# Interaction-network kernel: stack load first, longer warm-up, matmuls on zeros between groups 0 and 1, reordered high parts

### What is the reference?

```python
# x: (2048, 39, 16); W0: (1, 39*39, 128); W1: (1, 39*128, 128); all float32
x0 = xk = x
for W in (W0, W1):
    Hk, Hn = xk.shape[1], W.shape[-1]
    Wr = W.reshape(39, Hk, Hn)
    xk = jnp.einsum('bid,bjd,ijh->bhd', x0, xk, Wr)
    outs.append(xk)
y = jnp.sum(jnp.concatenate(outs, axis=1), axis=-1)   # (2048, 256)
```

### Which lines change?

The stack's load is issued ahead of the pick matrices' load. The warm-up has 9 matmuls on zeros in place of 7. The load of group 1's second x tile goes behind those of the first squares and of W0's full rows. TensorE runs 4 more matmuls on zeros, into `pg`, between groups 0 and 1. On ScalarE the squares of groups 0 and 1 go ahead of the high part (1, 1), and `x1_out(0)` ahead of (1, 2) and (1, 5). On VectorE the low part of W0's second piece goes ahead of product (1, 1).

```diff
-WARM = 7
+WARM = 9
+BRIDGE = 4
...
+            sp.dma_start(xst[:, :], xstack).then_inc(stack_in, 16)
             sp.dma_start(pick8[:, :, :], pick).then_inc(pick_in, 16)
-            sp.dma_start(xst[:, :], xstack).then_inc(stack_in, 16)
             load_w0(0)
             load_w0(1)
             load_x(1, 0)
-            load_x(1, 1)
             load_pair(0)
             load_w0_full(0)
+            load_x(1, 1)
             load_x(1, 2)
             load_x(1, 3)
...
             for g in range(NG):
+                if g == 1:
+
+                    for _ in range(BRIDGE):
+                        nc.tensor.matmul(pg[:, 1, :], zeros[:, 0:H], zeros[:, :], start=True, stop=True)
                 if g >= 2:
                     g_pair(g - 2, 0)
...
             high(1, 0)
+            squares_whole()
             high(1, 1)
-            squares_whole()
             high(1, 4)
+            x1_out(0)
             high(1, 2)
             high(1, 5)
-            x1_out(0)
             high(1, 3)
...
             w0_split_low(0)
             product(1, 0)
+            w0_split_low(1)
             product(1, 1)
-            w0_split_low(1)
             low(1, 0)
             product(1, 2)
```

### Where does the old version spend its time?

The page is one execution under the profiler, slowest core; times in us unless marked ns, Lnnn a source line. Parts: engine busy times, 40 slices in busy tenths (PEclk is TensorE's granted clock), DMA queues, the critical chain, the costliest instruction groups (busy, mean ns, idle before and its releaser), DMA issues.

```text
span 89.1 us, 1411 instructions; the slowest of 8 cores (86.2 to 89.1 us)
## 1 busy us (share of the span) xinstructions
PE 81.0 (91%) x438; PEld 59.8 (67%) x438; DVE 65.0 (73%) x92; ACT 60.9 (68%) x108; POOL 46.4 (52%) x42
## 2 busy tenths in 40 slices
PE   3949999739999998999999999999999999999960
PEld 3626334128757667687686776776776899999950
DVE  4235936989970999995999995995179969789700
ACT  5028354596909988978977986966995967677210
POOL 6050696799791799969858759632501730000000
PEclk9999999995799999999999999999999999999998
DMA  0879999999999999999999996011000010000001
GB/s 22 203 115 174 264 223 325 310 267 264 353 254 297 393 354 256 300 280 238 275 358 299 318 298 178 19 34 40 0 0 0 7 58 0 0 0 0 0 0 59
DMA packets 8252, 15.23 MB, mean 171 GB/s; under 512 B 1306, under 2 KB 3304, under 8 KB 8246
## 3 DMA queue, kind: packets, MB, share of 16 engines
q1 hardware_dynamic: 8246, 15.16, 60.2%
HBM read 14.89 MB, written 0.26 MB: 170 GB/s over the span
## 4 chain that ended last, share of the span: by engine, by line
PE 60%; DVE 11%; DMA 9%; issue 6%; SPq 5%; ACT 5%; DVEq 0%; ACTq 0%
PE acc L458 10%; DMA xo<-xop_dram 9%; PE pg L499 8%; PE acc L460 8%; PE acc L459 8%; PE acc L554 4%; PE acc L553 4%; PE acc L552 4%; PE turn L472 4%; DVE fl L752 3%; ACT fh L589 3%; DVE fp L746 2%; DVE gr L771 2%; PE acc L534 2%; PE acc L540 2%
## 5 line engine op out<-in xcount | busy, mean ns | idle before, releaser
L862 POOL TENSOR_TENSOR fl<-fs,fh 128x512 fp32r<-128x512 f32 x14 | 18.0, 1290 | 9.1 <-ACT fh L589 9.0
L458 PE MATMUL acc<-fh,w0h 128*128 128x512 f32 x42 | 19.0, 452 | 2.1 <-ACT x L615 1.9
L849 POOL TENSOR_TENSOR fs<-xo 128x512 f32<-128x512 f32 x14 | 17.9, 1282 | 1.6 <-DMA xo<-xop_dram 1.6
L752 DVE TENSOR_TENSOR fl<-fp,fh 128x512 fp32r<-128x512 f32 x21 | 14.3, 682 | 4.7 <-ACT fh L589 4.4
L460 PE MATMUL acc<-fl,w0h 128*128 128x512 f32 x42 | 17.0, 405 | 0.0
L459 PE MATMUL acc<-fh,w0l 128*128 128x512 f32 x42 | 17.0, 404 | 0.0
L746 DVE TENSOR_TENSOR fp<-xl,xo 128x512 f32<-128x512 f32 x21 | 14.1, 692 | 2.9 <-DMA xo<-xop_dram 2.6
L589 ACT ACTIVATE fh<-fp 128x512 fp32r<-128x512 f32 x21 | 12.6, 600 | 4.3 <-DVE fp L746 4.3
L458 PEld LDWEIGHTS acc<-fh,w0h 128*128 128x128 f32 x42 | 8.3, 198 | 6.1 <-ACT x L615 3.7
L499 PE MATMUL pg<-xbd,x1t 64*128 64x160 f32 x112 | 11.8, 321 | 0.4 <-DVE gr L771 0.4
L499 PEld LDWEIGHTS pg<-xbd,x1t 64*128 64x128 f32 x112 | 8.4, 186 | 5.3 <-issue 4.9
(11 more groups left out here) (78 smaller groups left out, 135.1 us busy)
## 6 DMA issues: line engine op xcount, KB each, us to landing
xo<-xop_dram SPq DMA_DIRECT2D x21, 256.0 KB, 7.7
xo<-xop_dram SPq DMA_DIRECT2D x7, 512.0 KB, 8.9
w1s<-w_dram SPq DMA_DIRECT2D x5, 448.0 KB, 7.6
xbd<-xd_dram SPq DMA_DIRECT2D x32, 40.0 KB, 6.8
xp<-xpairs_dram SPq DMA_DIRECT2D x4, 128.0 KB, 8.4
gr<-w0a_dram SPq DMA_DIRECT2D x1, 256.0 KB, 5.2
gr<-w0b_dram SPq DMA_DIRECT2D x1, 256.0 KB, 6.5
w1s<-w_dram SPq DMA_DIRECT2D x1, 256.0 KB, 8.8
```

Source lines behind the costliest of these rows:

```text
L458: nc.tensor.matmul(acc[:, :], w0h[:, t, :], fh[:, s, t, :], start=t == MAIN[0], stop=False)
L752: nc.vector.tensor_tensor(fl[:, g % 2, t, :], f_at(g, t), fh[:, g % 2, t, :], ALU.subtract)\
L849: nc.gpsimd.tensor_tensor(f_at(g, t), xo[:, g % XD, i, :], xo[:, g % XD, j, :], ALU.mult)\
L862: nc.gpsimd.tensor_tensor(fl[:, g % 2, t, :], f_at(g, t), fh[:, g % 2, t, :], ALU.subtract)\
```

### What were the times without the change?

| what | us |
|---|---|
| time, median of 3 runs (lowest to highest) | 92.43 (91.68 to 92.71) |
| the profiled execution's own time | 92.02 |
| its span on the slowest core, core 7 | 89.1 |
| spans of cores 0 to 7 | 87.3, 86.2, 86.6, 88.3, 87.7, 87.8, 87.9, 89.1 |
| mean granted TensorE clock of cores 0 to 7 | 0.980, 1.000, 1.000, 0.961, 0.981, 0.961, 0.961, 0.976 |

### What happened to the run time?

Change in run time: -3.1%.

| what | before | after |
|---|---|---|
| time, median of 4 runs each (lowest to highest), us | 92.46 (91.68 to 92.71) | 89.43 (89.32 to 89.79) |
| ratio, 95% interval | | 0.9693 (0.9629 to 0.9756) |
| the profiled execution's own time, us | 92.02 | 89.43 |
| its span on the slowest core (core 7), us | 89.1 | 87.4 |

A forecast was written before the change was run, and what follows sets the result against it. TensorE was taken to bound the kernel from group 1 on. The kept clock (1.7 us) and earlier copy (1.2) sum to 2.9 us at most; 2.8 was taken off the median, giving 89.6 us, range 88.5 to 91.4.

The forecast's parts named there:

- The low clock costs 1.7 us: Group 1's start, slowest core: clock at 0.60 over 4.2 us after idling; zeros filling about half the idling should save 1.7 us.
- The copy ahead of two high parts gives 1.2 us more: ScalarE's list, group 0: x1's copy overtakes two high parts of 0.6 us each, saving 1.2 us.
- What is lost before group 1 ends reaches the end: TensorE, busy nine tenths from group 1 on: earlier losses reach the kernel's end; 3.0 us lost against 2.9 in spans.
- the two cores compared in the prediction: Cores 7 and 1: group 1 starts 1.32 us later on core 7, low clock costs 1.7; spans 89.1 and 86.2 us.
- Nothing is counted for the earlier stack: Group 0: the earlier stack may give half a microsecond, but group 1's products wait for x tiles; counted as nothing.
- The second x tile, about 1 us later, could hold up the products: Group 1, strongest way to no gain: late tile delays products and x1's copy, clock still falls; about 93.0 us.

The follow-up runs named there:

- the early start alone: The kernel before with the stack loaded ahead of the pick matrices and 9 warm-up matmuls for 7; time not comparable, median span 88.0 us against 87.75.
- all but the early start: The changed kernel with the pick matrices loaded first again and 7 warm-up matmuls; ratio 0.977 (0.944 to 1.010) to the kernel before.

### Why was the prediction right in its time and wrong in its sum?

The forecast was 89.6 us in a range of 88.5 to 91.4; 89.43 was measured (92.46 before). The main cause of the gain is that TensorE's granted clock no longer falls in group 1. Before, six of the eight cores idled there for ScalarE's copy of x1 (1.51 to 1.93 us) and then ran at 1.2 GHz, the lower of the two levels, for some 3 us: from group 0's copy to group 1's took 8.04 to 8.20 us on them and 6.59 on the two that kept the clock. With the four matmuls on zeros alone, everything else as before, the clock stayed at 1.00 on all eight cores, and the time fell from 92.12 to 89.94 us (ratio 0.976, interval 0.969 to 0.983). In the profiled executions of the whole change and of the kernel before, the cores that lose it in group 1 or 2 go from six to three.

*The low clock costs 1.7 us.* Right. The steps with and without the fall differ by 1.54 us (8.13 in the mean of the six, 6.59), and the zeros alone gave some 2.2 us, with an interval from 1.6 up.

*The copy ahead of two high parts gives 1.2 us more.* This is the step that failed: the sum added two terms that overlap. On the slowest core the copy did come that much sooner (0.03 us behind group 0's last matmuls in place of 1.27). ScalarE's new order alone gave 1.2 us (92.12 to 90.91, ratio 0.986, 0.980 to 0.993), but in its trace the clock also stays up on all eight cores, where TensorE's idle time is down to 0.69 us. The earlier copy as such was worth little: with ScalarE's order alone group 0's copy came 1.86 us earlier on the median core than with the zeros alone (15.91 and 17.77 us), but group 2's only 0.32 us earlier (30.85 and 31.17), and group 7's 0.20. Cores 1 and 2 say the same of the whole change: they kept the clock in both kernels, their copy of group 0 came 1.85 and 2.40 us earlier, and in the profiled executions their spans are only 0.2 and 0.8 us shorter. By the times alone the sum is not refuted, as 1.2 and 2.2 us make 3.4 against 3.0 and each can be off by over half a microsecond; it is these traces that speak against it.

*What is lost before group 1 ends reaches the end.* This held for delays in the kernel before: from group 1's copy to group 7's all eight cores took 40.9 us, so a core that was late there stayed late, and the two cores compared in the prediction show just that. It did not hold for a gain. With the whole change the slowest core was 2.79 us ahead at group 0's copy, 3.01 at group 1's, and 1.44 at group 2's; from there on little changed (1.75 at group 7's). Two things take the gain back. The high parts that group 0's copy overtook now stand ahead of group 1's copy in ScalarE's list: eleven steps in place of nine, which took at least 7.06 us from copy to copy in every kernel with the new list, where the old list took 6.57 to 6.81 at the full clock. And group 2's x tiles land hardly earlier: on the slowest core the second product on GpSimd begins at 20.88 us after 0.75 us of waiting for its load (21.45 before), and a high part that waits for it stands ahead of the copy too. TensorE then idles for 1.32 us, and on three of eight cores, the slowest among them, the clock falls behind that: 0.59 over 4.2 us on the slowest, and 8.3 us from group 1's copy to group 2's in place of 6.7. On these three the fall has only moved.

*Nothing is counted for the earlier stack.* No run speaks against it. With the early start alone the cores that can be compared had spans of 86.7 to 88.4 us, median 88.0, against 87.75 for the kernel before on that chip; with all but the early start the median was 85.6. In the trace of the whole change group 0's last matmuls end at 15.76 us in place of 17.31 on the slowest core, and that is given back with the rest.

*The second x tile, about 1 us later, could hold up the products.* It did not on the slowest core: the first product of group 1 began at 12.23 us there, 12.51 before.

That the total came out right all the same is in part luck. The sum promised 2.9 us off the slowest core's span; that span fell by 1.7 us (89.1 to 87.4). A further 0.9 us came from outside the spans, where no term of the sum lay: the time exceeded the slowest span by 2.9 us in the profiled execution before (2.4 to 3.0 in twelve executions of that kernel elsewhere) and by 1.9 to 2.1 in the four after. What makes this up is not shown.

Whether the reordered lists add anything to the zeros stays open. Lists and zeros without the early start had a ratio of 0.977 (0.944 to 1.010), the zeros alone 0.976. The cores' median span was 2.15 us under the kernel before on that chip with lists and zeros (85.6 and 87.75), and 1.4 with zeros alone on another chip (86.8 and 88.2); the slowest span of an execution was in the mean 2.1 us under it (87.0 and 89.1) and 2.3 (87.4 and 89.7). What VectorE's new order and the moved load do by themselves was not tried.

The Trainium skill, "TensorE: Matmul & The Clock Gate", section "Loop structure matters more than you think", says that VectorE's copy out of PSUM between two output tiles does not cool TensorE, where the next tile's matmuls follow at once. That agrees with the runs only as far as the matmuls do follow: with ScalarE's late copy before, six of eight cores lost the clock; with ScalarE's order alone, where TensorE idled for 0.69 us, none did.

### What carries over to other kernels?

Before two effects of one idle stretch are added, ask whether one part of the change would remove both: a few matmuls on zeros in the gap, or a shorter gap, each save the same clock. A step that is moved ahead in a list leaves those that it overtook for later, so ask what they now hold up. A stage that starts earlier is worth only what the next stage's loads and its slowest queue can follow, so read the step times group by group, on all cores, up to where they become equal. And a dip removed at one gap can come back at the next one that has the same cause, here a copy that stands behind other work in ScalarE's list.

### What did the runs show of the hardware?

The length of the idle stretch alone does not decide whether the clock falls. Ahead of group 1 before the change, six cores fell behind 1.51 to 1.93 us and two kept 1.00 behind 1.40 and 2.06; ahead of group 2 after it, three fell behind 1.32, 1.33 and 2.07 and four kept 1.00 behind 1.20 to 1.51. With the zeros alone the 0.51 to 0.95 us left behind them were safe on all eight cores; 0.69 us was not on one core of four of the changed kernel without the zeros, which had idled for 1.39 us shortly before. With the four matmuls on zeros alone all eight cores kept the clock where six had lost it, and the four took 1.2 us.
